# First tile of a two-layer graph attention kernel: loads reordered, key weights in halves, high products first, zero matmuls ahead, first scores behind a ninth tile

**Profiler page.** How to read it: one execution, slowest core, us unless ns; L and a number is a source line. 1 busy time by engine, 2 the same in 40 slices (tenths; PEclk the granted TensorE clock), 3 DMA queues, 4 the chain that set the end, 5 groups by cost and what they waited for, 6 DMA issues and landing times.

```text
span 1690.5 us, 54220 instructions
## 1 busy us (share of the span) xinstructions
PE 1658.2 (98%) x22528; PEld 1327.5 (79%) x22528; DVE 1320.7 (78%) x1608; ACT 606.3 (36%) x913; POOL 882.3 (52%) x912
## 2 busy tenths in 40 slices
PE   7999999999999999999999999999999999999986
PEld 6888887778888788888787888788778878888865
DVE  3888788788787787887888777777777778788666
ACT  4343333333333333334443333333333333333322
POOL 2455555554554554556666545445445455554455
PEclk9999999999999999999999999999999999999998
DMA  6344445434444444464654334334433443343333
GB/s 213 74 126 129 114 117 147 114 114 134 118 126 124 124 130 114 124 175 116 163 148 117 102 97 112 108 89 107 114 95 102 112 104 101 101 107 96 79 92 95
DMA packets 126572, 197.52 MB, mean 117 GB/s; under 512 B 19344, under 2 KB 60304, under 8 KB 126352
## 3 DMA queue, kind: packets, MB, share of 16 engines
q1 hardware_dynamic: 126352, 194.14, 42.0%
HBM read 76.62 MB, written 50.33 MB: 75 GB/s over the span
## 4 chain that ended last, share of the span: by engine, by line
PE 97%; POOL 1%; DMA 1%; DVE 1%; issue 0%; ACT 0%; SPq 0%; POOLq 0%; DVEq 0%
PE ps_d L456 30%; PE ps_d L458 28%; PE ps_d L457 28%; PE ps_s L477 6%; PE ps_y L495 5%; POOL w_stage L920 0%; DMA w_stage<-hidden 0%; POOL e_s L876 0%; DMA w_stage<-wqkv 0%; POOL x_res L926 0%; DVE xt_l L765 0%; SPq L392 0%; DVE stats L820 0%; DVE y_l L829 0%; DVE wqk_l L776 0%
## 5 line engine op out<-in xcount | busy, mean ns | idle before, releaser
L456 PE MATMUL ps_d<-xt_h,wqk_l 128*128 128x512 f32 x1024 | 409.7, 400 | 9.5 <-DVE xt_l L765 9.5
L458 PE MATMUL ps_d<-xt_h,wqk_h 128*128 128x512 f32 x1024 | 408.8, 399 | 0.0
L457 PE MATMUL ps_d<-xt_l,wqk_h 128*128 128x512 f32 x1024 | 404.2, 395 | 0.0
L876 POOL TENSOR_TENSOR e_s<-e_s,row_inv 128x1024 f32<-128x1024 f32 x128 | 241.2, 1906 | 117.2 <-DVE row_inv L738 117.1
L882 POOL TENSOR_TENSOR v_s<-v_s,b_v 128x512 f32<-128x512 f32 x128 | 167.6, 1311 | 230.8 <-ACT v_s L622 230.7
L926 POOL TENSOR_TENSOR x_res<-x_res,b_p 128x512 f32<-128x512 f32 x122 | 194.1, 1592 | 130.0 <-DMA x_res<-x 68.3
L765 DVE TENSOR_TENSOR xt_l<-x_in,xt_h 128x512 fp32r<-128x512 f32 x128 | 170.6, 1337 | 115.1 <-ACT xt_h L605 114.5
L741 DVE STREAM_TRANSPOSE t_p<-e_s 128x512 f32<-128x512 f32 x256 | 167.0, 690 | 89.7 <-POOL e_s L876 89.6
L456 PEld LDWEIGHTS ps_d<-xt_h,wqk_l 128*128 128x128 f32 x1024 | 192.6, 188 | 56.5 <-DVE xt_l L765 9.5
L457 PEld LDWEIGHTS ps_d<-xt_l,wqk_h 128*128 128x128 f32 x1024 | 192.9, 188 | 46.9
L458 PEld LDWEIGHTS ps_d<-xt_h,wqk_h 128*128 128x128 f32 x1024 | 193.0, 188 | 44.9
(11 more groups left out here) (51 smaller groups left out, 2172.5 us busy)
## 6 DMA issues: line engine op xcount, KB each, us to landing
p_t<-t_p SPq DMA_DIRECT2D x512, 128.0 KB, 2.4
x_in<-x_t SPq DMA_DIRECT2D x64, 256.0 KB, 3.5
x_res<-x SPq DMA_DIRECT2D x64, 256.0 KB, 2.8
hidden<-z_s SPq DMA_DIRECT2D x64, 256.0 KB, 2.0
hidden_t<-z_t SPq DMA_DIRECT2D x64, 256.0 KB, 2.2
x_in<-hidden_t SPq DMA_DIRECT2D x256, 64.0 KB, 2.1
x_res<-hidden SPq DMA_DIRECT2D x58, 256.0 KB, 2.9
out<-z_s SPq DMA_DIRECT2D x58, 256.0 KB, 2.1
```

Source lines behind the costliest of these rows:

```text
L456: nc.tensor.matmul(ps, lhs_l(t), rhs_h(t), start=(t == 0), stop=False)
L457: nc.tensor.matmul(ps, lhs_h(t), rhs_l(t), start=False, stop=False)
L458: last = nc.tensor.matmul(ps, lhs_h(t), rhs_h(t), start=False, stop=(t == KT - 1))
L876: nc.gpsimd.tensor_tensor(e, e, row_inv[b][:].unsqueeze(2).to_broadcast([P, H, NODES]), ALU.mult).then_inc(normed, 1)
```

**Old kernel.**

- median of 3 runs: 1693.09 us (1692.42 to 1693.17)
- profiled execution: 1692.4 us, span 1690.5 us
- TensorE matmul busy: 1658.2 us, 98% of the span
- VectorE, GpSimd, ScalarE busy: 78%, 52%, 36%
- chain that ended last: TensorE 97%

**Task.**

```python
def layer(x, Wqkv, bqkv, Wproj, bproj, adj):
    b, n, e = x.shape                                    # 128, 64, 512
    qkv = (x @ Wqkv + bqkv).reshape(b, n, 3, 16, 32)
    q, k, v = jnp.transpose(qkv, (2, 0, 3, 1, 4))
    mask = adj + jnp.eye(n, dtype=adj.dtype) > 0
    scores = jnp.einsum('bhnd,bhmd->bhnm', q, k) / jnp.sqrt(32.0)
    scores = jnp.where(mask[None, None], scores, jnp.finfo(scores.dtype).min)
    y = jnp.einsum('bhnm,bhmd->bhnd', softmax(scores), v)
    return jnp.transpose(y, (0, 2, 1, 3)).reshape(b, n, e) @ Wproj + bproj
x = layernorm(x + layer(x, *weights_0, adj))
x = layernorm(x + layer(x, *weights_1, adj))
```

**Modification.** SyncE loads the first x tile ahead of the key weights, and the first piece of these in two halves of 128 columns: one behind the first x tile, the other behind the fourth. ScalarE casts and VectorE subtracts the halves separately, in that order. TensorE first runs 11 matmuls on a buffer of zeros, written by VectorE, whose result nothing reads. Then the first tile runs four `high x high` products as soon as the high parts are there, four with the low part of the weights, and four with the low part of x. The first scores move behind a ninth tile, the first of the next group; ScalarE's order around the first two exponentials follows.

```diff
@@ SyncE
-            load_w(0, K0)
-            for m in range(4):
+            def load_k0(half, done):
+                w = weights[0][0].rearrange("(t p) n -> p t n", p=P)
+                sp.dma_start(k0_half(w_stage[0], half), k0_half(w[:, :, E:E + HALF_E], half)).then_inc(done, LOADED)
+
+            load_x(0, 0, 0)
+            load_k0(0, k0_in)
+            for m in range(1, 4):
                 load_x(0, m * P, m)
+            load_k0(1, w_in[0])
             load_w(0, K1)
@@ TensorE
+            def first_tile():
+                pe.wait_ge(k0_high, 1)
+                pe.wait_ge(xh_kept, GROUP)
+                for r in range(KT):
+                    nc.tensor.matmul(ps_d[0][:], wqk_h[:, r, E:E + P], xt_h[0][:, r, :], start=(r == 0), stop=False)
+                pe.wait_ge(k0_low, 1)
+                for r in range(KT):
+                    nc.tensor.matmul(ps_d[0][:], wqk_l[:, r, E:E + P], xt_h[0][:, r, :], start=False, stop=False)
+                pe.wait_ge(xt_kept, GROUP)
+                for r in range(KT):
+                    last = nc.tensor.matmul(ps_d[0][:], wqk_h[:, r, E:E + P], xt_l[0][:, r, :],
+                                            start=False, stop=(r == KT - 1))
+                last.then_inc(qk_done, 1)
+
             first = Slot(0, 0, 0)
-            pe.wait_ge(xt_kept, GROUP)
-            for t in range(TILES):
-                if t == 0:
+            pe.wait_ge(warm_ready, 1)
+            for _ in range(WARM):
+                nc.tensor.matmul(ps_y[:, 0, :, :, :], y_h[0][:, 0:P], y_h[0][:], start=True, stop=True)
+            first_tile()
+            for t in range(1, TILES):
+                if t == 1:
                     pe.wait_ge(wk_low, 1)
...
                 qk_tile(t, 0)
+            pe.wait_ge(xt_kept, AHEAD)
+            pe.wait_ge(qk_kept, TILES - 1)
+            qk_tile(TILES, 0)
             pe.wait_ge(qk_kept, TILES)
             scores(first, 0)
-            pe.wait_ge(xt_kept, AHEAD)
-            for t in range(TILES, TILES + 2):
-                qk_tile(t, 0)
+            qk_tile(TILES + 1, 0)
             pe.wait_ge(wv_low, 2)
@@ ScalarE
-            split_w(0, K0)
+            def split_k0(half, loaded, high):
+                act.wait_ge(loaded, LOADED)
+                nc.scalar.copy(k0_half(piece_of(K0, wqk_h, wv_h, wp_h), half), k0_half(w_stage[0], half)).then_inc(high, 1)
+
             for m in range(GROUP):
                 act.wait_ge(x_loaded[m], LOADED)
                 keep_xh(0, m, x_in[m])
+                if m == 0:
+                    split_k0(0, k0_in, k0_high)
+            split_k0(1, w_in[0], w_high)
             split_w(0, K1)
...
-            for plus in range(BOTH):
-                keep_qk(TILES + plus, 0, 0, TILES + plus + 1)
-                exp(first, plus)
+            keep_qk(TILES, 0, 0, TILES + 1)
+            exp(first, 0)
+            keep_qk(TILES + 1, 0, 0, TILES + 2)
             for plus in range(BOTH):
                 copy_v(first, plus)
+                if plus == 0:
+                    exp(first, 1)
                 next_xh(first, AHEAD + plus)
@@ VectorE
+            nc.vector.memset(y_h[0][:].bitcast(FP32), 0.0).then_inc(warm_ready, 1)
             nc.vector.memset(minus_half[:], -0.5).then_inc(mask_step, 1)
             for m in range(AHEAD):
-                if m in (0, GROUP):
-                    piece = K0 + m // GROUP
-                    dve.wait_ge(w_high, piece + 1)
-                    low_part(0, piece).then_inc(wk_low, 1)
+                if m == 1:
+                    low_k0(0, k0_high, k0_low)
+                if m == GROUP:
+                    low_k0(1, w_high, wk_low)
+                    dve.wait_ge(w_high, K1 + 1)
+                    low_part(0, K1).then_inc(wk_low, 1)
                 dve.wait_ge(xh_kept, m + 1)
                 keep_xl(m // GROUP, m % GROUP, x_in[m % 4])
```

**Outcome.** Run time stayed within half a per cent, up by 0.29%.

| | before | after |
|---|---|---|
| median of 9 runs | 1692.27 us (1690.49 to 1693.17) | 1697.04 us (1695.23 to 1701.41) |
| ratio | | 1.0029, 95% interval 1.0019 to 1.0039 |
| profiled execution | 1692.4 us, span 1690.5 us | 1695.23 us, span 1693.4 us |

The kernel became slower by 0.29%; the medians lie 4.8 us apart. The profiled execution of the changed kernel is the shortest of its nine, so its trace shows a part of the loss.

A forecast was written before the change was run, and what follows sets the result against it. TensorE was taken to bound the kernel, busy for 98% of the span. The second tile 3.5 us earlier and the covered 0.78 us wait summed to 4.3 us less: 1688.8 us, range 1687.8 to 1690.9.

The forecast's parts named there:

- The first matmul at 8.1: Start of TensorE: first real matmul at 8.1 instead of 9.49, one 256 KB piece less ahead of the last x tile.
- The fast clock at the first tile: First tile takes 12 x 0.23 = 2.8 us, second starts near 10.9, 3.5 us earlier; without the fast rate, 1690.9.
- The low parts and value weights still arrive in time.: Start of the kernel: low parts of x and weights, and value weights, arrive in time despite the new load order.
- The first scores behind a ninth tile: TensorE's first scores: the ninth tile ahead covers a 0.78 us wait; the later softmax still has some 9 us spare.
- the wait of 0.78 us: TensorE's wait ahead of the first scores in the kernel before, claimed to be covered by the ninth tile.
- a softmax 2.8 us later in TensorE's order: Less softmax room before the mixing; a wait there would give 1694, the strongest way to slower; chance of slower 0.02.
- All of it reaches the end.: Whole kernel: with no later slack in TensorE, all of the 4.3 us saved reaches the end.

**Why the prediction was wrong.**

The forecast was 1688.8 us, faster by 4.3; measured were 1697.04 against 1692.27, slower by 0.29% (ratio 1.0029, interval 1.0019 to 1.0039). **The main cause is two new waits of TensorE for ScalarE**, 1.7 us ahead of the third tile and 1.84 us at a query tile in the first pass of the loop. With both taken away (the first scores put back ahead of the ninth tile, and the first key tile moved out by ScalarE ahead of the casts of x tiles 5 to 8) and the loads, the halves, the order of products and the zero matmuls left as changed, the kernel took 1692.44 us against 1691.83 before, ratio 1.0002 (0.9993 to 1.0011). With the scores alone put back the ratio was 1.0015, with the key tile alone moved out earlier 1.0013, so each is about half of the loss. The prediction put both waits at nothing; its steps follow one by one.

**The first matmul at 8.1.** It came at 8.98. The prediction let the last x tile land one 256 KB piece earlier, at the rate of before. But the new order of loads moved more slowly: in the first 10 us the DMA engines were as busy as before (0.80 and 0.79) and carried 232 GB/s instead of 264; the halves of the weights, whose rows are half as long, are the likely reason, which no run tried by itself. The stretch 0 to 10 us before, and then after (TensorE's busy us and count, granted clock, DMA share, GB/s):

```profile
0.00:10.00 10.00, 0.51 (x1) 1.00 0.80 264
```

```profile
0.00:10.00 10.00, 6.08 (x14) 1.00 0.79 232
```

The last of the four casts was over at 8.83, where it had been over at 8.62. What is left of the early start, 0.51 us, comes from not waiting for low parts.

**The fast clock at the first tile.** The prediction let 11 zero matmuls raise the clock, since TensorE had sped up before after about as long a run, and made it a condition that the fast rate outlasts the gap; it took that for the likely case. It did not hold: all twelve matmuls of the first tile took 0.43 us, the pace of 1.2 GHz, and the second tile started at 14.23 instead of 10.9. In this execution the step failed before the gap: the 11 zero matmuls took 5.06 us, all at 0.43 each, so there was no fast rate that the gap of 2.18 us could have ended. In another trace with 11 (only the first key tile moved out earlier) they did turn fast, 4.17 us in all, and the tile behind a gap of 3.16 us was slow. In none of the five traces with 11 was the whole tile fast. With 17 zero matmuls it was, at 0.23 us per matmul, the pace of 2.4 GHz, in both traces: the second tile started at 11.63 behind a gap of 0.73 us, and at 12.38 behind one of 1.24 us. The longer run and the shorter gap came together, so what each did is not shown; ones in place of zeros, with 11, left the tile half slow. The Trainium skill, page "TensorE: Matmul & The Clock Gate", section "Part 1: The HAM clock gate", says that the slow rate is the default, that activity lifts it and that idling brings it back; these runs agree, with 0.23 us per matmul late in the 17 zeros, and 0.43 again behind the gap of 3.16 us.

**"The low parts and value weights still arrive in time."** They do, and that was the wrong list. The third tile needs the PSUM bank of the first, and ScalarE empties it in program order, behind the casts of x tiles 5 to 8. Splitting the key weights, with the second half loaded behind the fourth x tile, put off their last low part from 7.03 to 10.40, SyncE held the load that reuses their buffer until then, and the x loads behind it were issued from 10.86 instead of 7.66. The casts ended at 18.2 instead of 15.9, and the third tile started at 18.98 instead of 17.30, where it stood in TensorE's timeline before:

```profile
17.30 0.39 PE L456 MATMUL ps_d<-xt_h,wqk_l 128*128 128x512 f32 x1
```

With the bank emptied ahead of the casts, and that alone changed, it started at 17.43 and the kernel took 1693.84 us. That shows the bank; why the casts were late is read from the timelines, and no run put the loads back. The prediction traced the data of the first tiles and not the buffers.

**The first scores behind a ninth tile.** Moving them saved the wait of 0.78 us, as forecast. The prediction named the cost too, a softmax 2.8 us later in TensorE's order, and set it aside because the shuffle had 9 us to spare before the mixing. The mechanism was right and the place was wrong: room has to be measured at every wait on the chain, and a tighter one stands earlier. In the loop ScalarE moves a query tile out behind the exponential of the next pair. Before, the timelines of ScalarE and then of TensorE had

```profile
61.18 1.06 ACT L617 ACTIVATE e_s<-e_s 128x1024 f32<-128x1024 f32 x1 [2.07 <-DVE e_s L729]
62.15 0.67 ACT L602 ACTIVATE q_t<-ps_d,b_qk 128x512 f32<-128x512 f32 x1
```

```profile
53.56 1.82 PE L477 MATMUL ps_s<-k_t,q_t 32*64 32x64 f32 x128
...
63.82 0.39 PE L456 MATMUL ps_d<-xt_h,wqk_l 128*128 128x512 f32 x1
```

so the bank was free at 62.82 for a tile that began at 63.82: 1.0 us of room. After, the exponential came 3.73 us later, and TensorE was 0.95 us late (the second scores, 54.51 against 53.56). ScalarE and TensorE after:

```profile
64.91 1.06 ACT L650 ACTIVATE e_s<-e_s 128x1024 f32<-128x1024 f32 x1 [5.02 <-DVE e_s L770]
65.88 0.67 ACT L635 ACTIVATE q_t<-ps_d,b_qk 128x512 f32<-128x512 f32 x1
```

```profile
54.51 1.65 PE L492 MATMUL ps_s<-k_t,q_t 32*64 32x64 f32 x128
```

3.73 - 0.95 - 1.0 = 1.78, against the 1.84 us that TensorE waited in the trace (up to 66.60). With the scores put back ahead of the ninth tile, this wait was gone and the 0.8 us were back; the kernel took 1695.24 us.

**"All of it reaches the end."** This step held as far as it was tried. Without the two waits and with 17 zero matmuls the scores started 2.12 us earlier than before and the first mixing too; the median was 1690.17 against 1691.83, ratio 0.9993 (0.9984 to 1.0002), so the gain is likely and not clear of the spread.

**What stays open.** The changed kernel's trace puts it 2.89 us behind at the first mixing, and its median lies 4.8 us behind. The rest hangs on the two waits in some way, since it went with them: without them the kernel could not be told from the one before (ratio 1.0002). It is likely the clock: in the traces of three other runs a new wait of 1.9 to 4 us was followed by a stretch at 0.50 of the clock (seven to eleven matmuls, an estimated 1.4 to 2.2 us lost at 0.43 instead of 0.23 each), which the shortest of the nine executions, the profiled one, was spared. The mean granted clock of each execution leans that way: 0.993 to 0.994 in the three shortest of the changed kernel, 0.990 in the longest (1701.41 us), though 0.993 in the second longest (1698.66). No trace of a longer execution of the changed kernel shows such a stretch, so this stays open.

**What to carry to other kernels.**

Before a load or a weight piece is split, follow its buffer as well as its data: who waits for the last part before the buffer is filled again, and what stands behind that wait in the same in-order queue. Room for a step that moves later is the smallest room at any wait of its chain, here 1.0 us at a PSUM bank and not the 9 us at the end of the chain. Matmuls that are to raise the clock have to go on until it has risen, and close to the first real one: here 11 with gaps of 1.9 us and more gave in no trace a first tile that was fast throughout, and 17 with gaps of 0.73 and 1.24 us did in both.

**What was not expected of the hardware.**

A wait of TensorE in the middle of a busy stretch can be followed by slow matmuls, and so cost more than its length. Around waits of 1.9, 2.8 and 4.0 us the granted clock fell to 0.50: behind the longest the matmuls were slow at once, behind the other two some 1.2 to 1.5 us after the work went on, and 7 to 11 matmuls went at 0.43 us instead of 0.23. It does not happen each time: after waits of 1.69 and 1.84 us in the changed kernel's trace, and of 2.3 us in the run with ones, the clock stayed at 1.00. That the wait caused the fall is inferred from their order. Also, the granted clock reads 1.00 in the profile before the first rise, where the pitch of 0.43 us is that of 1.2 GHz; only after a fall does it read 0.50.
